# First chunk's projection alone with banks of its own, and a new order of the last chunks' work

## The chip, the cores and the metric

One core of a Trainium2 chip. The metric is the device time of one execution, in microseconds. Its engines are TensorE (PE; weight loads PEld), VectorE (DVE), ScalarE (ACT), GpSimd (POOL) and SyncE (SP, which issues the DMAs). Each engine works through a queue of its own in program order; between engines there are only semaphores.

## What is computed

A transformer block over 2048 tokens of 128 features: linear attention with a second-order Taylor feature map, layer norm, a routed mixture of experts in two layers (12 experts, top 3), layer norm.

```python
q, k, v = (x @ W for W in (Wq, Wk, Wv))       # 16 heads, features 16, values 64
qf, kf = taylor_exp(q), taylor_exp(k)         # [1, x / d^(1/4), vec(x x^T) / (sqrt(2) sqrt(d))]
A = tril(einsum('bhnf,bhmf->bhnm', qf, kf))
y = einsum('bhnm,bhme->bhne', A, v)
z = 1.0 / (einsum('bhlf,bhlf->bhl', qf, cumsum(kf, axis=2)) + EPS)
x = layernorm(x + (y * z[..., None]).reshape(b, l, -1) @ Wo)
xa = x @ P_w.T
C1, C2, C3 = (top3_softmax(xa @ U.T) for U in (U1, U2, U3))
h = gelu(sum_e C1[:, e] * (x @ W1[e].T))      # exact gelu
y = sum_e C2[:, e] * (h @ W2[e].T) + C3 @ b2
out = layernorm(x + y)
```

## The kernel before

The tokens are 16 chunks of 128 (NCH), four to a group of 512 columns (GRP, CPG). `chunk(k)` is written out for each engine: chunk k is attended, chunk n = k + 1 is prepared (features, scores, keys, values), and chunk c = k - 1 goes through the experts (LAG = 1). Ahead of the loop chunk 0 is prepared; behind it, with f = 14 and g = 15, a tail written out by hand finishes attention of chunk 15 and the experts of chunks 14 and 15. Every order is the program order of a queue.

Names. `project_unit(U)` (L228) makes one of four units (q0, q1, k0, k1) of a whole group, 512 columns; VectorE's `take_query_unit` (L784) and ScalarE's `take_unit` (L553) copy it to `qk`. Units 0 to 3 stand ahead of chunk 0, unit 4 and unit 5 in chunk 0 (unit 5 at its very end), and each later one in a chunk of its own. `query_features` (L244, matmuls at L266), `query_rest` (L270, L277) and `scores` (L281, L288) follow; `query_squares` (L566, L570), `rest_squares` (L574) and `score_squares` (L579, L583) on ScalarE and `mask_scores` (L804, L808) on VectorE take their results. Scores, features, keys (bank A), values (banks C and B) and unit copies share the four PSUM banks `abcd`; `s01` holds the growing state, `ef` the attention result and, for a time, expert results. Keys and values are `in_parts` products (L294 to L296, three matmuls each: high by high, low by high, high by low). `key_diagonal` (L813, VectorE), `key_products` (L1056, GpSimd) and `key_constant` (L685, ScalarE) complete the key features; `attend` (L313) uses them, `grow_state` and `grow_delta` (L354, L368) add them to the state, `add_delta` (L828) is VectorE's part of that. `normalize` (L791), `turn_y` (L383), `project_y` (L393), `add_residual` (L839), `deviation` (L1070, GpSimd) and `norm` (L848) lead to the chunk's first layer norm; `turn_x1` (L404), `route` (L412), `find_tops`, `choose`, `routing_sum` (L859 to L880), `routing_mix` (L1098) to the routing weights; `first`, `first_mult`, `first_products`, `first_sum` (L417, L895, L631, L902), `gelu`, `turn`, `hidden_low`, `bias2`, `second`, `second_mult`, `second_products`, `second_sum` (L440, L922, L659, L928) to the experts' result, and `output_stats` (L935), `output_deviation` (L1076, GpSimd), `output` (L670) to the last layer norm and the DMA out.

Expert weights come as float32 into `w_raw` and are split into high and low parts: w1 in chunk 0 by ScalarE (L624) and VectorE (L882), w2 by GpSimd (L1108) at the end of its chunk 0, after w2 was loaded over w1 in the same tensor (the DMA at L219 waits for w1's low parts). The first group of xT (512 columns) is loaded for itself, ahead of the rest.

## Time and profile before

| | us |
|---|---|
| median of 3 runs | 417.2 (415.93 to 417.47) |
| profiled execution | 415.11 |
| its span in the profile | 413.3 |
| busy in it: PE, PEld | 372.7, 282.9 |
| busy in it: DVE, ACT, POOL | 270.6, 266.2, 137.2 |

The profile is of one execution. Its times count from the start of the span; 1.8 us of the execution lie outside it. TensorE is busy 90% of the span, in the loop nearly all of it; the ends of matmuls are modelled. "Granted clock" is the share of TensorE's full clock of 2.4 GHz that it was given in a stretch; 0.50 is its lower level of 1.2 GHz. In a timeline, rows of like instructions are merged (x8), and the idle time stands before the row with what ended it.

### The profile page before, as it was taken

To read this page: it belongs to the slowest core of one execution; us is meant where nothing else is said; L and a number is where in the kernel's file an instruction comes from. 1 tells how busy PE (TensorE), PEld (TensorE's weight loads), DVE (VectorE), ACT (ScalarE), POOL (GpSimd) and SP (SyncE) were. 2 spreads that over 40 slices of the span, in tenths; PEclk is the share of its full clock that TensorE was granted. 3 is DMA by queue.
4 is the path that set the end of the run, shared out by engine and by line. 5 is a ranking of instruction groups with operands and counts; after the bars stand their busy time and mean duration, and the time that the engine had idled before them with its cause. 6 is when DMAs were issued, how large, how long until landed. Compare 5 with 4: busy or idle time off the path is not lost.

```text
span 413.3 us, 13227 instructions
## 1 busy us (share of the span) xinstructions
PE 372.7 (90%) x5519; PEld 282.9 (68%) x5519; DVE 270.6 (65%) x662; ACT 266.2 (64%) x531; POOL 137.2 (33%) x239
## 2 busy tenths in 40 slices
PE   5489799999999999999999999999999999997633
PEld 2257577777777777777777687777777777876521
DVE  3364157686767677686767677686767676776453
ACT  2466276767767677767777687667677676864431
POOL 2042905233151616233251616242251616102110
PEclk9688699999999999999999999999999999999866
DMA  8602000000000000000000000000000000000000
GB/s 256 189 2 78 2 4 1 3 9 3 8 2 2 10 2 8 3 7 3 8 4 8 2 3 8 2 8 4 9 2 10 2 2 10 2 8 8 0 6 6
DMA packets 5265, 7.26 MB, mean 18 GB/s; under 512 B 652, under 2 KB 3928, under 8 KB 5208
## 3 DMA queue, kind: packets, MB, share of 16 engines
q1 hardware_dynamic: 5208, 6.44, 5.0%
q8 instruction: 44, 0.72, 0.8%
q14 instruction: 13, 0.11, 0.1%
HBM read 5.39 MB, written 1.05 MB: 16 GB/s over the span
## 4 chain that ended last, share of the span: by engine, by line
PE 76%; ACT 14%; DVE 5%; issue 3%; POOL 1%; DMA 1%; SPq 0%; POOLq 0%; DVEq 0%; ACTq 0%
PE ef L337 8%; PE s L363 7%; PE ef L400 7%; PE ef L340 7%; PE abcd L294 6%; PE abcd L288 5%; PE abcd L296 4%; PE abcd L295 4%; PE abcd L266 4%; ACT prod L639 4%; ACT L621 4%; PE abcd L235 4%; PE ef L349 3%; PE ef L294 2%; ACT yT L600 2%
## 5 line engine op out<-in xcount | busy, mean ns | idle before, releaser
L1068 POOL TENSOR_TENSOR kf<-k 128x1088 f32<-128x1088 f32 x30 | 66.7, 2246 | 15.4 <-ACT k L681 14.9
L337 PE MATMUL ef<-st,qf 128*64 128x66 f32 x960 | 61.5, 227 | 2.2 <-issue 0.5
L340 PE MATMUL ef<-v,at 128*64 128x66 f32 x1024 | 62.6, 225 | 0.0
L337 PEld LDWEIGHTS ef<-st,qf 128*64 128x64 f32 x960 | 51.2, 140 | 8.1 <-issue 7.4
L340 PEld LDWEIGHTS ef<-v,at 128*64 128x64 f32 x1024 | 53.3, 140 | 0.1
L570 ACT ACTIVATE qf<-abcd,cst 128x1024 f32<-128x1024 f32 x32 | 33.9, 1111 | 26.1 <-PE abcd L266 26.1
L808 DVE SCALAR_TENSOR_TENSOR at<-abcd,cst 128x1024 f32<-128x1024 f32 x32 | 38.7, 1224 | 15.3 <-ACT abcd L583 15.3
L1073 POOL TENSOR_TENSOR ve<-mv,cst 128x1 f32<-128x1 f32 x16 | 3.1, 192 | 118.5 <-DVE mv L846 118.5
L583 ACT ACTIVATE abcd<-abcd,cst 128x1024 f32<-128x1024 f32 x32 | 34.5, 1083 | 11.3 <-PE abcd L288 11.3
L363 PEld LDWEIGHTS s<-v,kf 128*64 128x64 f32 x840 | 28.6, 138 | 18.5 <-issue 16.7
L890 DVE TENSOR_TENSOR prod<-ef,mix_all 128x512 f32<-128x512 f32 x29 | 20.1, 693 | 32.0 <-PE ef L296 32.0
L621 ACT ACT_TABLE_LOAD x31 | 39.8, 1283 | 1.3 <-PEq L1184 0.7
L588 ACT ACTIVATE v<-abcd 128x512 f32<-128x512 f32 x32 | 19.2, 601 | 26.8 <-PE abcd L296 26.7
L363 PE MATMUL s<-v,kf 128*64 128x66 f32 x840 | 34.9, 229 | 0.0
L400 PEld LDWEIGHTS ef<-wo_sb,yT 128*128 128x128 f32 x256 | 29.9, 192 | 6.2 <-issue 5.3
L400 PE MATMUL ef<-wo_sb,yT 128*128 128x128 f32 x256 | 32.9, 282 | 0.7 <-ACT yT L600 0.7
L890 DVE TENSOR_TENSOR prod<-abcd,mix_all 128x512 f32<-128x512 f32 x35 | 24.0, 691 | 14.0 <-PE abcd L296 12.7
L933 DVE TENSOR_REDUCE x_all<-prod 128x128 f32<-128x1792 f32 x16 | 32.2, 2011 | 0.1
L908 DVE TENSOR_REDUCE hsum<-prod 128x128 f32<-128x1536 f32 x16 | 28.1, 1753 | 0.5
L294 PE MATMUL abcd<-wkv_hi,x_hi 128*128 128x512 f32 (+1 forms) x47 | 21.9, 466 | 2.6 <-DVE at L808 2.5
L594 ACT ACTIVATE st<-s 128x455 f32<-128x455 f32 x30 | 16.1, 538 | 11.0 <-PE s L363 11.0
L801 DVE TENSOR_TENSOR yn<-ef,rden 128x512 f32<-128x512 f32 x32 | 22.1, 691 | 1.1
(132 smaller groups left out, 806.0 us busy)
## 6 DMA issues: line engine op xcount, KB each, us to landing
out<-x_all SPq DMA_DIRECT2D x16, 64.0 KB, 1.5
xT_all<-xT SPq DMA_DIRECT2D x1, 768.0 KB, 7.2
w_raw<-w1T SPq DMA_DIRECT2D x1, 768.0 KB, 4.3
w_raw<-w2T SPq DMA_DIRECT2D x1, 768.0 KB, 5.3
w_raw<-wkv SPq DMA_DIRECT2D x1, 640.0 KB, 5.1
wo_sb<-wo SPq DMA_DIRECT2D x1, 512.0 KB, 8.8
wqk_sb<-wqk SPq DMA_DIRECT2D x1, 256.0 KB, 2.7
xT_all<-xT SPq DMA_DIRECT2D x1, 256.0 KB, 3.1
```

What stands on the lines that cost most here:

```text
L294: nc.tensor.matmul(dst, xp_hi[:], w_hi[:, cols], start=True, stop=False)
L337: nc.tensor.matmul(ef[half, p, c:c + VW], qf[k % 2][:, h, half], st[:, h, :], start=first, stop=False, skip_group_check=True)
L340: mm = nc.tensor.matmul(ef[half, p, c:c + VW], at[:, h, half], v1[:, h, :], start=first and not k, stop=True, skip_group_check=True)
L363: mm = nc.tensor.matmul(s01[half, b, c:c + VW], kf[:, h, half], v1[:, h, :], start=(k == 0 and h == HPB * b), stop=True, skip_group_check= ...
L400: mm = nc.tensor.matmul(EB[:, 0:D], yT[:, j, :], wo_sb[:, j, :], start=(j == 0), stop=(j == NH * DV // P - 1))
L570: nc.scalar.activation(qf[n % 2][:, 8 * p:8 * p + 8, :], abcd[:, 2 * p:2 * p + 2, :].rearrange("p g (j n) -> p (g j) n", j=4), ACT.Square, ...
L583: nc.scalar.activation(pair, pair, ACT.Square, bias=one_col, scale=0.25).then_inc(sq_ready, 1)
L621: nc.scalar.activation(table_out[:, loads[0]:loads[0] + 1], table_probe[:], function)
L808: nc.vector.scalar_tensor_tensor(out=at[:, heads, :], in0=abcd[:, 2 * p:2 * p + 2, :].rearrange("p g (j n) -> p (g j) n", j=4), scalar=1.0 ...
L890: return nc.vector.tensor_tensor(prod[:, 2 * u:2 * u + 2].rearrange("p a d b -> p a b d"), src[:].rearrange("p (a b d) -> p a b d", a=2, b=2),
L933: nc.vector.reduce_sum(x1_all[:, c], prod2[:].rearrange("p a d b -> p d a b"), AX_XY).then_inc(y_ready, 1)
L1068: nc.gpsimd.tensor_tensor(out4, here, ahead, ALU.mult).then_inc(kp_ready, 1)
```

## The change

Head. The first load of xT has 128 columns instead of 512; units 0 to 3 are projected for chunk 0 alone, 128 columns each (`project_first`, `take_first`). The other 384 columns of the group follow in chunk 0 between `attend(0, 0)` and `query_features(1)` (`project_rest`, `take_rest`). Keys and values of chunk 0 go to banks of `s01` and `ef` (KEY_BANK, VALUE_BANKS) and don't wait for the masked scores; values stand ahead of keys. Unit 4 goes to `bank[1]` in chunk 0, between `attend(0, 1)` and `turn_y`; unit 5 to B where unit 4 was. The routers' product stands in chunk 0, and `grow_state(0, 0)` is not split there. The w1 casts go from ScalarE and VectorE to GpSimd, into its chunk 0 ahead of `deviation(0)`, with w2's behind them; w2 has a tensor of its own, and its load and that of x stand behind w1's on SP. `x1T` has two chunks instead of all.

Tail. `second_sum` can be made in two halves of the columns. TensorE: `turn_y(g, 0)` stands ahead of `attend(g, 1)`, `turn_x1(g)` ahead of `bias2(f)`, `route(g)` behind a third of `second(f)`. VectorE: the sum and statistics of chunks 13 and 14 stand behind work of the next chunk, in halves. ScalarE: `take_turned_x1(g)` and `routing_exp(g)` ahead of `second_products(f)`, outputs of 13 and 14 later. GpSimd: `output_deviation` of 13 and 14 behind `routing_mix(g)`. The last chunk's results have other banks.

```diff
-        FIRST_BANKS = [(C, FB, B)] * (NCH - 2) + [(C, DB, B), (B, C, EB)]
-        SECOND_BANKS = [(DB, EB, C)] * (NCH - 2) + [(C, DB, B), (EB, B, DB)]
+        FIRST_BANKS = [(C, FB, B)] * (NCH - 2) + [(C, DB, B), (bank[0], bank[1], EB)]
+        SECOND_BANKS = [(DB, EB, C)] * (NCH - 2) + [(C, DB, B), (bank[0], DB, B)]
-        TURN_Y_BANKS = [(A, EB)] * NCH
+        KEY_BANK = [bank[0]] + [A] * (NCH - 1)
+        VALUE_BANKS = [(EB, bank[1])] + [(C, B)] * (NCH - 1)
+        TURN_Y_BANKS = [(A, EB)] * (NCH - 1) + [(A, bank[0])]
...
-                sp.dma_start(xT_all[:, 0:GRP], xT[:, 0:GRP]).then_inc(in_qk, 16)
+                sp.dma_start(xT_all[:, 0:P], xT[:, 0:P]).then_inc(in_qk, 16)
...
                 sp.dma_start(w_raw[:], w1T).then_inc(in_w1, 16)
-                sp.wait_ge(w1_lo_ready, NU)
-                sp.dma_start(w_raw[:], w2T).then_inc(in_w2, 16)
+                sp.dma_start(x_all[:], x.rearrange("(c p) d -> p c d", p=P)).then_inc(in_x, 16)
+                sp.dma_start(w2_raw[:], w2T).then_inc(in_w2, 16)
...
+                def project_first(u, dst):
+
+                    if u == 0:
+                        pe.wait_ge(in_qk, 32)
+                    nc.tensor.matmul(dst[:, 0:P], wqk_sb[:, u], xT_all[:, 0:P], start=True, stop=True).then_inc(unit_done, 1)
+
+                def project_rest(u, dst):
+
+                    if u == 0:
+                        pe.wait_ge(in_xT, 16)
+                    nc.tensor.matmul(dst[:, P:GRP], wqk_sb[:, u], xT_all[:, P:GRP], start=True, stop=True).then_inc(unit_done, 1)
+
                 def wait_qk(n):
 
                     G = n // CPG
-                    pe.wait_ge(qk_ready_v, 2)
-                    pe.wait_ge(qk_ready, 2 + 4 * G)
+                    pe.wait_ge(qk_ready_v, 3 if n else 2)
+                    pe.wait_ge(qk_ready, 5 + 4 * G if n else 2)
...
                     attend(k, 0)
+                    if k == 0:
+                        for u in range(4):
+                            if u % 2 == 0:
+                                pe.wait_ge(at_ready, u // 2 + 1)
+                            project_rest(u, abcd[:, u])
                     query_features(n)
-                    grow_state(k, 0, range(0, 3))
+                    if k:
+                        grow_state(k, 0, range(0, 3))
                     attend(k, 1)
+                    if k == 0:
+                        project_unit(4, bank[1])
...
-                    grow_state(k, 0, range(3, HPB))
+                    grow_state(k, 0, range(3 if k else 0, HPB))
...
-                    if k == 0:
-                        pe.wait_ge(kd_ready, 2)
-                        project_unit(5, A)
...
-                for U in range(4):
-                    project_unit(U, abcd[:, U])
+                for u in range(4):
+                    project_first(u, abcd[:, u])
                 query_features(0)
                 query_rest(0)
                 scores(0)
-                keys(0)
                 values(0, 0)
                 values(0, 1)
+                keys(0)
...
                 attend(g, 0)
                 pe.wait_ge(v_ready, 2 * g + 2)
-                first(f, 2)
                 pe.wait_ge(prod2_v, 2 * f)
                 pe.wait_ge(prod2_a, f)
+                first(f, 2)
                 first(f, 0)
+                pe.wait_ge(z_ready, g)
+                turn_y(g, 0)
                 attend(g, 1)
                 first(f, 1)
-                pe.wait_ge(z_ready, g)
-                turn_y(g, 0)
                 turn_y(g, 1)
-                pe.wait_ge(yt_ready, 2 * g + 2)
                 project_y(g)
+                pe.wait_ge(prod1_v, 2 * f + 2)
                 turn(f)
+                turn_x1(g)
                 bias2(f)
                 pe.wait_ge(prod1_a, f + 1)
                 second(f, 2)
-                pe.wait_ge(prod1_v, 2 * f + 2)
+                route(g)
                 second(f, 1)
                 second(f, 0)
-                turn_x1(g)
-                route(g)
                 first(g, 2)
...
                 score_squares(0, 0)
+                act.wait_ge(init_g, N_INIT_G)
+                take_values(0, 0)
                 score_squares(0, 1)
+                take_values(0, 1)
                 take_keys(0)
-                take_values(0, 0)
-                take_values(0, 1)
+                take_rest(1)
+                take_rest(2)
+                take_rest(3)
                 key_constant(0)
...
-                second_products(f)
                 take_turned_x1(g)
                 routing_exp(g)
+                second_products(f)
...
+                take_hidden(g)
+                output(f - 1)
+                second_products(g)
                 output(f)
-                take_hidden(g)
-                second_products(g)
                 output(g)
...
                     normalize(k, 0)
+                    if k == 0:
+                        take_query_unit(0, 5, slice(P, GRP))
+                        key_diagonal(0)
...
-                second_sum(f - 1)
-                output_stats(f - 1)
                 take_routes(f)
                 find_tops(f)
                 normalize(g, 0)
                 choose(f)
                 routing_sum(f)
+                second_sum(f - 1, 0)
                 normalize(g, 1)
                 first_mult(f, 0)
                 first_mult(f, 1)
                 first_sum(f)
                 add_residual(g)
+                second_sum(f - 1, 1)
                 norm(g)
                 hidden_low(f)
                 add_bias2(f)
-                second_mult(f, 1)
-                second_mult(f, 0)
                 take_routes(g)
                 find_tops(g)
                 choose(g)
-                second_sum(f)
-                output_stats(f)
+                second_mult(f, 1)
                 routing_sum(g)
+                second_mult(f, 0)
                 first_mult(g, 0)
                 first_mult(g, 1)
                 first_sum(g)
+                output_stats(f - 1)
+                second_sum(f, 0)
                 hidden_low(g)
+                second_sum(f, 1)
                 add_bias2(g)
                 second_mult(g, 1)
+                output_stats(f)
                 second_mult(g, 0)
                 second_sum(g)
                 output_stats(g)
...
                     take_x(k + 1)
+                    if k == 0:
+                        for u in ORDER:
+                            first_weights(u)
+                        for u in ORDER2:
+                            second_weights(u)
...
-                output_deviation(f - 1)
                 x1_low(f)
...
                 routing_picks(g)
+                routing_mix(g)
+                output_deviation(f - 1)
                 output_deviation(f)
-                routing_mix(g)
                 output_deviation(g)
```

## Rows read from the trace of the kernel before

**Rows 1.** Windows of 12 us: busy of PE, PEld, DVE, ACT, POOL; PEclk, DMA, GB/s.

```profile
40.00:52.00 12.00, 9.35 (x91) 6.86 (x90) 3.60 (x14) 3.71 (x10) 11.18 (x12) 0.72 0.01 1
64.00:76.00 12.00, 11.86 (x172) 8.47 (x168) 7.88 (x25) 6.95 (x18) 6.54 (x8) 1.00 0.01 2
```

**Rows 2.** Windows of 1 us, TensorE alone, in the head.

```profile
14.00:15.00 1.00, 0.12 (x19) 0.54 0.88 131
24.00:25.00 1.00, 1.00 (x28) 0.84 0.07 16
31.00:32.00 1.00, 1.00 (x48) 0.57 0.00 0
45.00:46.00 1.00, 0.84 (x9) 0.50 0.00 0
```

**Rows 3.** Timeline, head up to chunk 0: start, us, engine, line, operation, [idle before <- releaser].

```profile
4.29 5.15 PE L235 MATMUL abcd<-xT_all,wqk_sb 128*128 128x512 f32 x8 [4.29 <-DMA xT_all<-xT]
...
6.48 2.73 DVE L788 TENSOR_SCALAR qk<-abcd,cst 128x512 f32<-128x512 f32 x4 [5.63 <-PE abcd L235]
...
10.18 1.14 PE L266 MATMUL abcd<-qk,cst 32*128 32x512 f32 x8 [0.73 <-issue]
...
15.04 2.09 PE L288 MATMUL abcd<-qk 32*128 32x256 f32 x16 [0.92 <-ACT qx L577]
17.20 2.09 ACT L583 ACTIVATE abcd<-abcd,cst 128x1024 f32<-128x1024 f32 x2 [2.21 <-PE abcd L288]
...
20.73 0.79 PE L294 MATMUL abcd<-wkv_hi,x_hi 128*128 128x512 f32 x1
...
24.15 1.22 PE L340 MATMUL ef<-v,at 128*64 128x66 f32 x32
...
25.30 1.14 PE L266 MATMUL abcd<-qk,cst 32*128 32x512 f32 x8
```

**Rows 4.** Page, DMA: rate in the 40 slices; one load, KB, us to landing.

```profile
GB/s 256 189 2 78 2 4 1 3 9 3 8 2 2 10 2 8 3 7 3 8 4 8 2 3 8 2 8 4 9 2 10 2 2 10 2 8 8 0 6 6
...
xT_all<-xT SPq DMA_DIRECT2D x1, 256.0 KB, 3.1
```

**Rows 5.** Views of single lines, L235 and L606: ns min/median/max, then start times.

```profile
L235 PE MATMUL abcd<-xT_all,wqk_sb x32: 590/592/1223, 4.3 to 273.6; 128*128 128x512 f32 x32
...
L606 ACT ACTIVATE x1T_all<-abcd x16: 277/278/278, 45.6 to 390.1; 128x128 f32<-128x128 f32 x16
```

**Rows 6.** Timeline, rest of chunk 0 and start of chunk 1.

```profile
30.72 0.51 PE L277 MATMUL abcd<-qk,cst 32*32 32x128 f32 x32 [0.95 <-ACT yT L600]
...
42.11 0.42 DVE L826 TENSOR_TENSOR kf<-kdiag,abcd 128x256 f32<-128x256 f32 x1
...
43.75 1.27 ACT L563 ACTIVATE qk<-abcd,cst 128x512 f32<-128x512 f32 x2 [1.53 <-PE abcd L235]
...
45.16 0.45 PE L410 MATMUL abcd<-cst,x_all 128*128 128x128 f32 x1 [1.45 <-ACT qk L563]
```

**Rows 7.** Timeline, GpSimd's products and weight casts, and one VectorE copy.

```profile
21.46 4.46 POOL L1068 TENSOR_TENSOR kf<-k 128x1088 f32<-128x1088 f32 x2 [14.94 <-ACT k L681]
...
22.68 1.15 DVE L995 COPY z_all<-sent_sb 128x240 f32<-128x240 f32 x1
...
44.33 0.61 POOL L1113 CAST w_hi<-w_raw 128x512 fp32r<-128x512 f32 x1
45.03 1.27 POOL L1115 TENSOR_TENSOR w_lo<-w_raw,w_hi 128x512 fp32r<-128x512 f32 x1
```

**Rows 8.** Timeline, tail.

```profile
374.17 0.47 PE L294 MATMUL abcd<-w_hi,x1T_hi 128*128 128x512 f32 x1 [1.68 <-POOL x1T_lo L1106]
...
392.15 2.01 DVE L933 TENSOR_REDUCE x_all<-prod 128x128 f32<-128x1792 f32 x1
...
395.95 0.25 POOL L1101 TENSOR_TENSOR mix_all<-ex,wr 128x36 f32<-128x36 f32 x1
...
397.56 1.75 DVE L908 TENSOR_REDUCE hsum<-prod 128x128 f32<-128x1536 f32 x1
```

More of the change, by code:

```diff
@@ L414, in route @@
                     pe.wait_ge(x1t_ready, k + 1)
[L415 removed]
+                    nc.tensor.matmul(A[:, P:P + NR * NE], x1T[:, k % 2], route_w[:], start=True, stop=True).then_inc(z_done, 1)
                 def first(c, u):
@@ L461, in chunk @@
                     turn_y(k, 1)
+                    if k == 0:
+                        pe.wait_ge(in_routers, 16 * 3)
+                        nc.tensor.matmul(FB[:, 0:NR * NE], pw_sb[:], uT_sb[:], start=True, stop=True).then_inc(rw_done, 1)
                     pe.wait_ge(yt_ready, 2 * k + 1)
@@ L563, in take_unit, with take_first, take_rest @@
                             last = nc.scalar.activation(qk[G % 2][:, 2 * u + e, :], src[:], ACT.Copy, scale=parity[e])
+                        last.then_inc(qk_ready, 1)
+                def take_first(u):
+                    act.wait_ge(unit_done, u + 1)
+                    nc.scalar.activation(qk[0][:, 2 + u, 0:P], abcd[:, u, 0:P], ACT.Copy).then_inc(qk_ready, 1)
+                def take_rest(u):
+                    act.wait_ge(unit_done, 4 + u + 1)
+                    if u >= 2:
+                        nc.scalar.activation(qk[0][:, 2 + u, P:GRP], abcd[:, u, P:GRP], ACT.Copy).then_inc(qk_ready, 1)
+                    else:
+                        for e in range(2):
+                            last = nc.scalar.activation(qk[0][:, 2 * u + e, P:GRP], abcd[:, u, P:GRP], ACT.Copy, scale=parity[e])
                         last.then_inc(qk_ready, 1)
@@ L701, in chunk @@
                         load_table(ACT.Gelu)
-                    if k == 0:
-                        for u in range(NU):
-                            expert_weights_high(u)
                     if k:
                         first_products(c)
+                    if k == 0:
+                        take_unit(4, bank[1])
                     take_turned_y(k, 0)
@@ L926, in second_mult, with second_sum @@
                       .then_inc(prod2_v, 1)
-                def second_sum(c):
+                def second_sum(c, half=None):
+                    cols = slice(0, D) if half is None else slice(half * D // 2, (half + 1) * D // 2)
                     dve.wait_ge(prod2_v, 2 * c + 2)
```

131 lines of the change are left out of this document (58 added, 73 removed).

## The prediction

> **What bounds the kernel now.** I read the windows of 12 us first. In the loop TensorE is busy 11.86 of 12 us at granted clock 1.00, so a microsecond saved in front of the loop or behind it reaches the end whole, and inside the loop the other engines' order wins nothing [rows 1]. From 40 to 52 us it is busy 9.35 of 12 at a mean clock of 0.72 [rows 1]. The windows of 1 us say where the clock goes: it falls in the window from 14 us, after a pause of TensorE, is back from 24, falls again from 31 and is down at 45 [rows 2]. Then the timeline of the head and of the tail, read together with the chain of waits: there the engines take turns. The first group's projection starts at 4.29 and takes 5.15; chunk 0 begins at 24.15 [rows 3], and chunk 1 stands behind a ScalarE copy. In the tail a chain of VectorE, GpSimd and ScalarE decides, up to 413.3. So the change is costed as two chains, head and tail, whose gains add.
>
> **Head, up to the first features.** TensorE waits for wqk and 512 columns of xT, until 4.29 [rows 3]. The second load falls from 256 KB to 64 KB; it took 3.1 us in all [rows 4]. Bounds on this gain: 0 (all of it latency) and 0.9; I take 0.6, as 192 KB less at the 256 GB/s of the first slice [rows 4] would be 0.75. Start: 3.7. The eight projection matmuls took 5.15 for 512 columns, the first ones twice as long as the median (1223 ns against 592) [rows 3, 5]. At that slow pace 128 columns cost 8 x 0.21 = 1.7. Units are copied by four VectorE operations, 2.73 for 512 columns, and by ScalarE, where 128 columns take 278 ns [rows 3, 5]; I put VectorE at the same. The last copy ends some 0.8 after TensorE, and the features start at 3.7 + 1.7 + 0.8 = 6.2 instead of 10.18 [rows 3]: gain 4.0. These matmuls took 1.14, with 5 us of TensorE's work in front of them; now it is 1.7. I expect the slow pace still, a loss of 1.1 (bounds 0 and 1.3). Gain so far: 2.9. The Trainium skill (TensorE: Matmul & The Clock Gate, section "The HAM clock gate") says that the default state is throttled and that activity releases it; the 1223 against 592 ns agree, and the rule speaks against a shortened projection, as the slow time moves on to the next matmuls. By it too this term is 2.9, and 4.0 without it.
>
> **Values, keys and the rest of the group.** Before, keys and values wait for the masked scores, whose banks they use: ScalarE starts to square at 17.20, the first values run at 20.73, chunk 0 starts at 24.15, 6.95 after the squaring [rows 3]. In banks of their own the values follow the scores at once: 1.6 + 1.3 + 0.6 at half clock, 3.5 in all, with squares, masks and copies beside it. Gain 3.4, total 6.3, chunk 0 at 17.8. What was left out of the projection comes back here: after the first attention half (1.22 [rows 3]) four units of 384 columns at 0.65 each, and the copies. ScalarE takes u = 1 to 3 (1.0 + 0.5 + 0.5, by columns from 278 ns), the first 1.5 after the attention's end; VectorE does normalize (1.1), the copy of u = 0 (1.05, by columns from its 2.73) and key_diagonal (1.3). The features of chunk 1 wait for both, so they start about 4.95 after chunk 0 does, where it was 1.15 (25.30) [rows 3]. That gives back 3.8: total 2.5, features at 22.75. TensorE's queue is in order: attend(0,1), unit 4 and the turns stand behind that wait, and VectorE's normalize(0,1) behind these. This is the dearest term, and its clock is open: full if it rises during the values, as it had risen from 24 after keys and values [rows 2]; at half the units cost 2.6 more.
>
> **Rest of chunk 0.** ScalarE loses three w1 casts and gets unit 4, 1.27 as unit 5 now [rows 6]; GpSimd makes the casts instead. The rest of the features (30.72 [rows 6]) keep their distance within 0.3: total 2.8. scores(1) ran at half clock, which fell at 31 after TensorE had paused, 0.95 of it at the end [rows 2, 6]. Unit 4 now fills that pause; I take full clock, 1.05 less (half of scores(0)'s 2.09 [rows 3]; bounds 0 and 1.05): total 3.85. VectorE's key_diagonal(1) ends at 42.5 [rows 6], now at 38.7. Unit 5 no longer stands behind it: its matmul and copy held chunk 1 until 45.16 [rows 6], 2.6 after that point. Chunk 1 begins at 38.75: gain 6.4.
>
> **Chunk 1's clock.** A mean of 0.72 over 12 us [rows 1] is 12 x 0.28 / 0.5 = 6.7 us at half clock, worth 3.3 at most. This fall followed the pauses round unit 5. Without them I take 2.6 of it (bounds 0 and 3.3). Head: 6.4 + 2.6 = 9.0.
>
> **Queues that steps are moved past.** On GpSimd six pairs of weight casts now stand ahead of deviation(0) and key_products(1). A pair is 0.61 + 1.27, three of each run 1.9 apart, VectorE idle [rows 7]: 11.4. With key_products(0) (4.46 [rows 7]), x's parts and deviation itself, rs(0) is ready 17.5 after the keys' copy, near 36.2. VectorE asks for it after add_delta(0), near 37.2. Cover: 1.0; beyond it each microsecond is lost, as norm(0), key_diagonal(1) and turn_x1(0) queue there. On SP x goes behind w1, which waits for VectorE's wkv parts near 9, and w2 no longer waits for w1_lo. The three are 2.6 MB, some 10 us at 256 GB/s [rows 4], so in by 22: x is needed at 34, w2 on GpSimd at 29. Nothing, unless one comes over 7 late.
>
> **Tail.** Before, first(14,2) starts at 374.17, 1.68 late, because x1_low stood on GpSimd behind output_deviation(13), and that behind second_sum(13) [rows 8]. Now TensorE goes from attention straight into first, 1.7 sooner; turn_y(15,0), 0.45, then stands ahead of attend(15,1): gain 1.2. project_y's first half overlaps the second copy, and norm(15) comes 1.5 sooner, near 383.4; half a second_sum lies beside GpSimd's deviation. From there: turn_x1(15) and the bias 1.3, one second product at half clock 1.6, route and its copy 0.6, tops and choice 1.4, picks, sum and mix 1.4: routing's weights near 389.7, where second_sum(14) (2.01 at 392.15) and its statistics held them until 395.95 [rows 8]. The other second products and three first products end near 391.2; ScalarE (exp, second products, table, first products, 4.0 in all) at 391.8. first_sum(15) starts at 392.0 instead of 397.56 [rows 8]: gain 5.5. Behind it the chain is as long as before. Its VectorE waits take in output_stats(13) (0.55) and half of second_sum(14) (1.0): 1.55 against the 1.6 until hidden_low(15) is wanted, so that cover is nearly zero; the other half ends before the first product of the last chunk; output_stats(14) stands between two products that come 1.3 apart, with 0.7 of work. If all covers fail: 0.3. ScalarE's two outputs wait in gaps too. Tail 5.5, bounds 4.0 (half clock through first(15)) and 7.0 (no clock loss in second(14)).
>
> **Sum.** 9.0 + 5.5 = 14.5 on a span of 413.3: 398.8. The profiled execution took 415.1, 1.8 outside the span, so 400.6; the median of the runs is 417.2, 2.1 above the profiled one, and I carry that over: **402.7**.
>
> **Rivals.** (1) Low clock in chunk 0: TensorE's pause before the features of chunk 1, about 1.2, is followed by a fall as at 31. Then the rest of the projection, the features, unit 4 and scores(1) run at half, 2.6 + 1 to 2.5 more: 406 to 408. For it: the falls of the head followed such pauses; against: otherwise TensorE works through chunk 0. (2) GpSimd late by 1 to 2 beyond its cover, with a pause for the clock: 404 to 406. For: cover of 1.0 in a sum of 17.5; against: no VectorE operation there is long. (3) The head does not hold: the rest of the projection gives all back and chunk 1 starts at the low clock; only the tail counts, 411 to 412. (4) Slower: casts on GpSimd and VectorE's reads exclude each other in chunk 0. A VectorE copy of 240 columns took 1.15 beside key_products, while one of 512 columns takes 0.68 [rows 3, 7]. If the casts stretch from 11.4 to 2.4 times (26.9: cover 1.0 plus 14.5) the whole gain is gone; at three times, 34, the result is 402.7 + 34 - 11.4 - 1.0 = 424. Against: key_products itself was not stretched in that collision. The Trainium skill (SBUF — State Buffer, "Who interferes with whom") has the rule: the two share a port pair under an exclusive lock, and whichever issues second blocks until the other ends; the slow copy agrees. By it GpSimd waits only for VectorE's few operations of certain forms, which is rival 2's size. (5) That the change does not do what it says: each queue's program order excludes it.
>
> **Chances.** Forecast, 399 to 404.5: 0.64. Rival 1: 0.17. Rival 2: 0.10. Rival 3: 0.05. Rival 4: 0.04. The range 399.0 to 408.5 holds the first three, less their edges: 0.85. A measurement here tells 0.5%, 2.1 us, from no change: faster 0.92, same 0.03, slower 0.05.
>
> **What would show it.** Right: first features near 6.2, values directly behind scores, chunk 0 near 18, features(1) near 22.8, turn_x1(0) near 39 with clock 1.00 behind it, the loop's chunks unchanged; first_sum(15) 5.5 sooner against the loop's end. Wrong: clock 0.5 between 20 and 35; norm(0) waiting for GpSimd's rs; weight casts over 2 us a pair; VectorE busy when hidden_low(15) or the last products come.

## The result, and the profile after

| | before | after |
|---|---|---|
| median of the runs, us | 417.19 (415.93 to 417.47) | 400.22 (399.35 to 401.56) |
| profiled execution, us | 415.11 | 399.35 |
| its span, us | 413.3 | 397.5 |

The ratio of the two is 0.9602, with a 95% interval of 0.9566 to 0.9638: 4.0% faster. 402.7 us was predicted.

The page of the kernel after: its span, and TensorE's busy tenths and granted clock in 40 slices.

```profile
span 397.5 us, 13268 instructions
...
PE   4888999999999999999999999999999999999762
...
PEclk9999999999999999999999999999999999999986
```

The granted clock shows 9 in every slice but the last two; but up to 18.25 us, most of the first two slices, this trace holds no record of the clock, and the view shows full there (more on this in the last section). In the first slice and the last two TensorE is busy least, so head and tail are still what is left.

The timeline of the head, after (start, us, engine, line, operation, idle before); it answers to [rows 3, 6].

```profile
3.60 2.08 PE L239 MATMUL abcd<-xT_all,wqk_sb 128*128 128x128 f32 x8 [3.60 <-DMA xT_all<-xT]
...
6.43 2.09 PE L272 MATMUL abcd<-qk,cst 32*128 32x512 f32 x8 [0.75 <-DVE qk L808]
...
12.48 2.09 PE L294 MATMUL abcd<-qk 32*128 32x256 f32 x16 [0.91 <-ACT qx L604]
...
14.50 0.80 PE L300 MATMUL ef<-wkv_hi,x_hi 128*128 128x512 f32 x1
...
18.00 1.25 PE L348 MATMUL ef<-v,at 128*64 128x66 f32 x32
...
23.07 1.14 PE L272 MATMUL abcd<-qk,cst 32*128 32x512 f32 x8 [1.03 <-DVE kf L846]
...
29.62 1.15 PE L294 MATMUL abcd<-qk 32*128 32x256 f32 x16
...
35.84 0.56 POOL L1095 TENSOR_TENSOR rs<-ve,cst 128x1 f32<-128x1 f32 x1
...
37.17 0.40 DVE L871 TENSOR_SCALAR x_all<-ef,mv,rs 128x128 f32<-128x128 f32 x1
...
38.41 0.42 DVE L846 TENSOR_TENSOR kf<-kdiag,abcd 128x256 f32<-128x256 f32 x1
...
38.98 0.30 PE L416 MATMUL abcd<-cst,x_all 128*128 128x128 f32 x1 [1.28 <-DVE kf L846]
```

The features start at 6.43 instead of 10.18, but take 2.09 instead of 1.14; the values stand directly behind the scores; chunk 0 starts 6.15 sooner (18.00 for 24.15). The features of chunk 1 come only 2.23 sooner (23.07 for 25.30), as the rest of the group's projection and the copies stand before them: what the head had won is mostly given back here, and won again by 38.98, where `turn_x1(0)` starts 6.18 sooner (45.16 before). The scores of chunk 1 now take 1.15. `norm(0)` (37.17) finds GpSimd's `rs`, the result of `deviation(0)`, 0.77 old.

Windows of 1 us and of 12 us, TensorE's columns as in [rows 2] and all engines as in [rows 1].

```profile
22.00:23.00 1.00, 0.03 (x1) 1.00 0.00 0
...
31.00:32.00 1.00, 1.00 (x11) 1.00 0.00 0
...
45.00:46.00 1.00, 1.00 (x33) 1.00 0.07 16
```

```profile
40.00:52.00 12.00, 11.41 (x221) 8.95 (x219) 5.17 (x22) 7.06 (x14) 2.94 (x8) 1.00 0.01 4
```

In the windows from 31 and 45 us, in which the clock had fallen before [rows 2], it is full, and it stays so behind the pause at 22. The window from 14, the other one of [rows 2], lies ahead of this trace's first record of the clock; the matmuls there ran at half pace. From 40 to 52 us TensorE is busy 11.41 at 1.00, where it was 9.35 at 0.72 [rows 1]. From `turn_x1(0)` to `turn_x1(1)` it is 23.30 us instead of 25.79. From there to `turn_x1(14)` nothing changes (297.90 and 297.94).

The timeline of the tail, after; it answers to [rows 8].

```profile
363.79 0.50 PE L300 MATMUL abcd<-w_hi,x1T_hi 128*128 128x512 f32 x1
...
374.44 0.41 DVE L871 TENSOR_SCALAR x_all<-ef,mv,rs 128x128 f32<-128x128 f32 x1
...
375.58 0.50 PE L300 MATMUL abcd<-w_hi,hT_hi 128*128 128x512 f32 x1
...
376.99 0.63 PE L301 MATMUL abcd<-w_lo,hT_hi 128*128 128x512 f32 x1
...
379.31 0.25 POOL L1122 TENSOR_TENSOR mix_all<-ex,wr 128x36 f32<-128x36 f32 x1 [0.51 <-DVE wr L900]
...
382.63 1.75 DVE L922 TENSOR_REDUCE hsum<-prod 128x128 f32<-128x1536 f32 x1
...
386.55 0.53 PE L300 MATMUL abcd<-w_hi,hT_hi 128*128 128x512 f32 x1
...
391.23 2.02 DVE L950 TENSOR_REDUCE x_all<-prod 128x128 f32<-128x1792 f32 x1
```

From `turn_x1(14)` (360.22) to the end of the span, which the page gives to 0.1 us, it is 37.28 us instead of 44.45. Put beside that start, the first products of chunk 14 come 1.75 sooner, `norm(15)` 1.86, the routing's weights of chunk 15 8.0 and `first_sum(15)` 6.3. Behind it another 0.9 is won, as the clock is full up to the first second product of chunk 15; before, that stretch had half clock from its start.

The three parts give the whole difference of the spans: 6.18 + 2.49 + 7.17 = 15.8.

### The profile page after: what moved, and what is told of

The parts are those of the page before. It is cut to its first block, busy times and chain, and to the rows that moved or that the text cites. A ratio compares the mean times of both kernels' runs of the same rounds, so it can differ in the third digit from the quotient of the medians.

```text
span 397.5 us, 13268 instructions
## 1 busy us (share of the span) xinstructions
PE 367.0 (92%) x5527; PEld 280.5 (71%) x5527; DVE 267.8 (67%) x663; ACT 265.7 (67%) x533; POOL 142.8 (36%) x245
## 4 chain that ended last, share of the span: by engine, by line
PE 78%; ACT 13%; DVE 5%; issue 3%; DMA 1%; POOL 0%; SPq 0%; POOLq 0%; DVEq 0%; ACTq 0%
PE ef L345 8%; PE s L371 8%; PE ef L408 7%; PE ef L348 7%; PE abcd L300 6%; PE abcd L272 5%; PE abcd L294 5%; PE abcd L302 4%; PE abcd L301 4%; ACT L648 4%; ACT prod L659 4%; PE ef L357 3%; PE ef L300 3%; PE abcd L232 2%; PE abcd L387 2%
## 5 line engine op out<-in xcount | busy, mean ns | idle before, releaser
L345 PE MATMUL ef<-st,qf 128*64 128x66 f32 x960 | 59.9, 224 | 2.1 <-issue 0.4
L348 PE MATMUL ef<-v,at 128*64 128x66 f32 x1024 | 61.2, 222 | 0.0
L345 PEld LDWEIGHTS ef<-st,qf 128*64 128x64 f32 x960 | 50.2, 137 | 7.7 <-issue 6.9
L348 PEld LDWEIGHTS ef<-v,at 128*64 128x64 f32 x1024 | 52.3, 138 | 1.0 <-issue 1.0
L371 PEld LDWEIGHTS s<-v,kf 128*64 128x64 f32 x840 | 28.1, 137 | 17.8 <-issue 16.0
L615 ACT ACTIVATE v<-abcd 128x512 f32<-128x512 f32 x30 | 18.0, 601 | 25.0 <-PE abcd L302 24.9
L950 DVE TENSOR_REDUCE x_all<-prod 128x128 f32<-128x1792 f32 (+1 forms) x18 | 32.5, 1805 | 0.0
L904 DVE TENSOR_TENSOR prod<-abcd,mix_all 128x512 f32<-128x512 f32 x33 | 22.8, 692 | 9.7 <-PE abcd L302 9.6
L659 ACT ACTIVATE prod<-abcd,mix_all 128x128 f32<-128x128 f32 x60 | 17.3, 379 | 6.5 <-issue 3.8
```

What stands on the lines that cost most here:

```text
L345: nc.tensor.matmul(ef[half, p, c:c + VW], qf[k % 2][:, h, half], st[:, h, :], start=first, stop=False, skip_group_check=True)
L348: mm = nc.tensor.matmul(ef[half, p, c:c + VW], at[:, h, half], v1[:, h, :], start=first and not k, stop=True, skip_group_check=True)
L371: mm = nc.tensor.matmul(s01[half, b, c:c + VW], kf[:, h, half], v1[:, h, :], start=(k == 0 and h == HPB * b), stop=True, skip_group_check= ...
L659: last = nc.scalar.activation(prod1[:, EU + j // 2, :, j % 2], src[:, j * D:(j + 1) * D], ACT.Copy, scale=mix_all[:, c, 0, 2 * EU + j:2 * ...
L904: return nc.vector.tensor_tensor(prod[:, 2 * u:2 * u + 2].rearrange("p a d b -> p a b d"), src[:].rearrange("p (a b d) -> p a b d", a=2, b=2),
```

## The experiments

Two kernels split the change: the head alone, and the tail alone. Their edits are the parts of the diff ahead of the prediction.

```diff
 # e1: head as after; tail as before, with its banks
-        FIRST_BANKS = [...] + [(C, DB, B), (bank[0], bank[1], EB)]
+        FIRST_BANKS = [...] + [(C, DB, B), (B, C, EB)]
 # e2: head as before; tail as after
-        KEY_BANK, VALUE_BANKS, project_first, project_rest, ...
```

> The changed head with the old tail (and the old banks of the last two chunks). Theory: head and tail are two chains with the loop, bound by TensorE, between them, so their gains add. The trace after has chunk 15's first matmuls... measured from the transpose of chunk 14's first norm, at 360.2 us where it was at 368.9: head 8.6 us, tail 7.2. So this kernel gains 8.6 on 417.2: 408.6 us, and its tail from that transpose to the end of the span is 44.4 us as before. Rival: the loop or the tail takes part of the head's gain back (the last chunks are bound by another engine that does not start sooner): 411 or more.

> The old head with the new tail. Theory: the tail's gain is its own, 7.2 us: 410.0 us, and from the transpose of chunk 14's first norm to the end of the span it takes 37.3 us. I had forecast 5.5 (411.7). Rival: part of the tail's 7.2 us belongs to TensorE's clock, which depends on how the stretch happens to lie: then the tail comes out between 38 and 39.5 us here, 411 to 412.

The head alone: 407.28 us beside 415.54 (ratio 0.9782, 0.9741 to 0.9824), `turn_x1(14)` at 360.25, the same as in the whole change. Its tail took 45.6 us in the trace where 44.4 were expected, so the old tail is not of one length either. The tail alone: 409.33 (0.9841, 0.9811 to 0.9871), 37.56 us from `turn_x1(14)` to the end, against 37.28; but the traced execution, 406.2 us, is the shortest of its kernel. The parts add: 0.9782 x 0.9841 = 0.963, against 0.960, well within the intervals. So head and tail can be looked at one by one.

**Where w2's casts stand.** They are moved on GpSimd from ahead of `deviation(0)` to behind `key_products(1)`, where they stood before.

```diff
                     if k == 0:
                         for u in ORDER:
                             first_weights(u)
-                        for u in ORDER2:
-                            second_weights(u)
...
                         key_products(k + 1)
+                    if k == 0:
+                        for u in ORDER2:
+                            second_weights(u)
```

> As the changed kernel, but GpSimd splits w2 behind deviation(0) and key_products(1), not ahead of them. Theory: the six pairs of casts end 0.8 us before VectorE asks for rs(0), so taking three pairs (5.7 us) away from that place changes nothing: 400.2 us within 0.5, and norm(0) stands at 37.2 us as before. Rival: GpSimd's queue bounds norm(0), and this is faster by 1 us or more.

404.28 us beside 415.54 (0.9731, 0.9700 to 0.9762): slower than the whole change by some 5 us, which neither theory nor rival had. `turn_x1(0)` is at 38.52, so GpSimd's earlier `rs` wins less than 0.5 there, but chunk 1 takes 28.91 us instead of 23.30. Its timeline, and windows of 1 us:

```profile
47.10 0.25 POOL L1110 TENSOR_TENSOR ex<-z_all,top_all 128x36 f32<-128x36 f32 x1
...
48.62 0.25 POOL L1122 TENSOR_TENSOR mix_all<-ex,wr 128x36 f32<-128x36 f32 x1 [0.51 <-DVE wr L900]
...
49.67 0.80 PE L300 MATMUL abcd<-w_hi,x1T_hi 128*128 128x512 f32 x1 [3.61 <-ACT qf L597]
```

```profile
48.00:49.00 1.00, 0.00 (x0) 0.84 0.00 0
...
50.00:51.00 1.00, 1.00 (x3) 0.50 0.00 0
```

GpSimd comes to the routing of chunk 0 only behind the casts, at 47.10; ScalarE's queue waits for that with its exp, and the squares of the features of chunk 2, which is prepared there, stand behind it. TensorE pauses 3.61 us before the first expert product, and the clock falls to 0.50 in the pause (0.84 in the window from 48). In the kernel before, the same casts stood at the same place (44.33 [rows 7]), but attention of chunk 1 ran at half clock beside them, and so the wait was covered. The gain in chunk 1 needs both, the full clock (e5, below, loses 1.9 of it without) and another place for w2.

**How much cover `norm(0)` has.** Three pairs of casts more on GpSimd, whose results nobody reads, behind w1's.

```diff
                             first_weights(u)
+                        for u in ORDER:
+                            cols = slice(u * EU * D, (u + 1) * EU * D)
+                            step(nc.gpsimd.tensor_copy(spare[:, 0], w_raw[:, cols]))
+                            step(nc.gpsimd.tensor_tensor(spare[:, 1], w_raw[:, cols], spare[:, 0], ALU.subtract))
```

> As the changed kernel, with three more pairs of weight casts on GpSimd (into a spare tile that nobody reads) ahead of deviation(0): 5.7 us more in its queue. Theory (cover): in the changed kernel rs(0) is ready at 36.4 us and VectorE takes it at 37.2, so the cover is 0.8 us and the rest, 4.9 us, is lost in front of chunk 1; TensorE's pause there may bring the low clock back in chunk 1, up to 2.5 us more. So 5 to 7.5 us slower than the changed kernel, 405 to 407.7 beside a kernel before of 417.2. Rival: GpSimd's place there has more cover than that: within 2 us of the changed kernel.

407.14 us beside 416.52 (0.9771, 0.9748 to 0.9794). In its timeline `rs` is 6.11 later than in the changed kernel (41.95 for 35.84), `norm(0)` 5.37 and `turn_x1(0)` 5.36:

```profile
41.95 0.55 POOL L1096 TENSOR_TENSOR rs<-ve,cst 128x1 f32<-128x1 f32 x1
...
42.54 0.41 DVE L872 TENSOR_SCALAR x_all<-ef,mv,rs 128x128 f32<-128x128 f32 x1 [5.37 <-POOL rs L1096]
...
44.34 0.44 PE L417 MATMUL abcd<-cst,x_all 128*128 128x128 f32 x1 [6.73 <-DVE kf L847]
```

So 0.75 of the 6.11 was cover, and each microsecond beyond it is lost one for one; chunk 1 then adds 1.9 more, as its clock falls. Each pair of casts took 1.91, as in [rows 7]; in the changed kernel VectorE worked 4.59 of the 11.51 us of the six pairs beside them.

**Units 4 and 5 where they were.** 

```diff
                     attend(k, 1)
-                    if k == 0:
-                        project_unit(4, bank[1])
...
-                        if unit_chunk(U) == k and U != 4:
+                        if unit_chunk(U) == k and U != 5:
...
                         second(c, 0)
+                    if k == 0:
+                        pe.wait_ge(kd_ready, 2)
+                        project_unit(5, A)
```

> As the changed kernel, but units 4 and 5 stand where they stood before: unit 4 behind keys(1), unit 5 at the end of chunk 0. Theory: unit 5's matmul and copy hold chunk 1 by 2.6 us, and TensorE's pauses (ahead of the rest of the features, and round unit 5) bring the low clock back, 1.05 us in scores(1) and 2.4 us in chunk 1: 400.2 + 2.6 + 3.4 = 406.2 us less up to 1 us as ScalarE has one copy less in the middle: 405 to 406, with matmuls of chunk 1 at half pace. Rival: only the place in the queue costs, not the clock: 402 to 403.

403.49 us beside 415.54 (0.9701, 0.9673 to 0.9729), or 404.7 on the 417.2 that the expectation counts with, between theory and rival. `turn_x1(0)` is 1.97 later, behind ScalarE's copy of unit 5 again, and chunk 1 takes 1.5 more, as the clock falls soon after its start (at 42.7):

```profile
29.10 1.15 PE L294 MATMUL abcd<-qk 32*128 32x256 f32 x16
...
40.95 0.30 PE L418 MATMUL abcd<-cst,x_all 128*128 128x128 f32 x1 [1.45 <-ACT qk L576]
```

The scores of chunk 1 still take 1.15, without unit 4 before them. Before, TensorE's pause there ended with ScalarE's copy of yT [rows 6], which stood behind 1.67 us of w1 casts (from 28.52); these are gone from ScalarE in e7 too, and its `query_rest` (27.67) has no idle time before it. In the changed kernel, with unit 4 there, 0.63 us are left of the pause.

**The split of the first projection by itself.** First, two waits that the change has and needn't: the features of chunk 1 wait for `key_diagonal(0)`, and w2's casts stand ahead of `deviation(0)`. In e6 the one is dropped (a wait for `at_ready`, which orders the bank, takes its place) and the others come behind `routing_mix(0)` in chunk 1. In e3 the group is then loaded and projected whole, ahead of chunk 0, as before; the banks of its own for keys and values and all else stay.

```diff
 # e6
                     if n:
-                        pe.wait_ge(kd_ready, n)
+                        if n > 1:
+                            pe.wait_ge(kd_ready, n)
+                        pe.wait_ge(at_ready, 2 * n)
...
                         routing_mix(c)
+                    if k == 1:
+                        for u in ORDER2:
+                            second_weights(u)
 # e3, on top of e6
-                for u in range(4):
-                    project_first(u, abcd[:, u])
+                for U in range(4):
+                    project_unit(U, abcd[:, U])
...
-                            project_rest(u, abcd[:, u])
```

> As the changed kernel, with w2's casts in chunk 1 behind routing_mix(0), where neither norm(0) nor chunk 1's routing queues behind them, and with the features of chunk 1 no longer waiting for key_diagonal(0) (its keys have a bank of their own). Theory: the features of chunk 1 then wait for ScalarE's last unit copy only, ending at 22.6 us: 0.4 us sooner than 23.07, all of which reaches the end: 0.4 us faster than the changed kernel, and chunk 1 takes 23.3 us as there, where the run with w2 behind key_products(1) took 28.9. Rival, from that run: GpSimd is busy round chunk 1 wherever w2 stands: 2 us or more slower.

> As the run without the key wait, but the first group is projected whole, 512 columns, as before the change; keys and values keep their own banks. It asks what the split alone is worth. Theory, by my own terms: the split wins 2.8 us until ScalarE's first squares (11.44 before, 8.65 after) and gives back 3.4 in chunk 0 (four units and their copies), so the whole group is as fast or up to 0.6 us faster than the run without the key wait. Rival: the split is what wins, and this is 2 us or more slower than that run.

e6: 398.93 us beside 416.52 (0.9578, 0.9552 to 0.9603), the features of chunk 1 at 22.37, `turn_x1(0)` at 38.30, 0.68 sooner than in the changed kernel; chunk 1 takes 23.29, so w2's casts cost nothing in their new place. e3: 400.09 (0.9591, 0.9559 to 0.9623), features of chunk 0 at 11.53, chunk 0 at 20.99, features of chunk 1 at 23.15, `turn_x1(0)` at 39.10. The timelines, e6 first:

```profile
22.37 1.14 PE L274 MATMUL abcd<-qk,cst 32*128 32x512 f32 x8 [0.66 <-issue]
...
38.30 0.30 PE L418 MATMUL abcd<-cst,x_all 128*128 128x128 f32 x1 [1.30 <-DVE kf L848]
```

```profile
23.15 1.14 PE L278 MATMUL abcd<-qk,cst 32*128 32x512 f32 x8 [1.00 <-DVE at L826]
...
39.10 0.30 PE L422 MATMUL abcd<-cst,x_all 128*128 128x128 f32 x1 [1.27 <-DVE kf L844]
```

By the split the features of chunk 0 come 5.2 sooner, chunk 0 3.2, and only 0.8 of it is left at the features of chunk 1 and at `turn_x1(0)`; the theory (e3 as fast or up to 0.6 faster) and its rival (2 or more slower) both missed. The intervals of e6, e3 and the changed kernel overlap, so these sizes rest on the traces; there the changed head itself stands at 38.64 to 38.98 (e8, e9 and the changed kernel). The banks, the casts' move and the queues' order together bring nearly all of the head's gain, and no run takes the banks and w1's casts apart; the split by itself gives back most of what it wins.

**The rest of the group in TensorE's pauses.** On top of e6: columns 128 to 512 are loaded behind the constants, projected between features, their rest and scores of chunk 0 in banks of `s01` and `ef`, and copied by VectorE there.

```diff
+                sp.dma_start(xT_all[:, P:GRP], xT[:, P:GRP]).then_inc(in_rest, 16)
                 sp.dma_start(wkv_sb, wkv).then_inc(in_kv, 16)
...
                 query_features(0)
+                project_rest(0, bank[0])
+                project_rest(1, bank[1])
                 query_rest(0)
+                project_rest(2, EB)
                 scores(0)
+                project_rest(3, FB)
```

> As the run without the key wait, but the other 384 columns are loaded by themselves behind the constants and projected where TensorE waits for ScalarE in the preparation of chunk 0: units 0 and 1 behind query_features(0), 2 behind query_rest(0), 3 behind scores(0), in the free banks of s01 and ef, copied by VectorE, which is idle there. Theory: what the split gave back in chunk 0 (3.8 us by the forecast) is then hidden: the features of chunk 1 follow the first attention half near 19 us instead of 23.07, and the result is 3 to 4.5 us faster than the changed kernel. Rival: the four units delay the chain of chunk 0 where they stand (1.3 us each at half clock), and no more than 1 us is won.

394.94 us beside 416.52 (0.9492, 0.9454 to 0.9529): faster than both kernels. Its timeline:

```profile
6.81 2.09 PE L279 MATMUL abcd<-qk,cst 32*128 32x512 f32 x8 [1.09 <-DVE qk L813]
...
8.83 2.93 PE L250 MATMUL s<-xT_all,wqk_sb 128*128 128x384 f32 x4
...
13.31 1.15 PE L301 MATMUL abcd<-qk 32*128 32x256 f32 x16
...
17.32 1.16 PE L355 MATMUL ef<-v,at 128*64 128x66 f32 x32 [0.27 <-DVE at L843]
...
19.36 1.14 PE L279 MATMUL abcd<-qk,cst 32*128 32x512 f32 x8 [0.89 <-DVE at L843]
```

The pauses between features and scores are filled by matmuls at half pace, the clock is recorded as full from 12.13 on (18.25 in the changed kernel), and the scores run in 1.15 where the changed kernel had 2.09; the features of chunk 1 come 3.71 sooner than there, and `turn_x1(0)` at 35.28 3.70 sooner. Of this 0.7 is e6's, on which the edit stands; beside e6 it is 3.0, and beside e3, without the split, 3.8. Nothing of the group is left for chunk 0, so the four units and their copies give nothing back there.

**The tail's halves and order.** e8 makes both sums whole at the places of their first halves. e9 has the second products of chunk 14 and their sum, whole, ahead of `routing_sum(15)`. Both stand on the changed kernel.

```diff
 # e8
-                second_sum(f - 1, 0)
+                second_sum(f - 1)
...
-                second_sum(f, 0)
+                second_sum(f)
 # e9
                 second_mult(f, 1)
-                routing_sum(g)
                 second_mult(f, 0)
+                second_sum(f)
+                routing_sum(g)
...
-                second_sum(f, 0)
...
-                second_sum(f, 1)
```

> On top of the changed kernel: second_sum of the last two chunks in one piece, at the places of the first halves (before: its two halves of about 1.0 us stand apart). Theory (the halves matter where VectorE has no cover left): second_sum(13) in one piece ends about 0.25 us after turn_y's second half is wanted, so +0.25; second_sum(14) in one piece ends 1.0 later than the point at which hidden_low(15) is wanted, so +1.0. From turn_x1(14) to the end 38.4 to 38.6 us where the changed kernel has 37.3; about 401.4 us beside 417.2 before. Rival (the order of the tail does all, the halves nothing): under 0.3 us.

> On top of the changed kernel: VectorE does the second products of chunk 14 and their sum, whole, ahead of routing_sum(15), as far as the order of before had it, with all else of the tail as changed. Theory (the order on VectorE is what held the routing's weights): the weights come 3.2 us later, at 382.8 instead of 379.6 counted as in the changed kernel's trace; first_sum(15) then starts about 1.6 later (the other second products and statistics are out of its way), and up to 1 more if TensorE's longer pause lowers the clock: 38.9 to 39.9 us from turn_x1(14) to the end instead of 37.3, 401.8 to 402.8 us. Rival (this order is worthless, the last chunk's products or ScalarE decide): within 0.3 us of the changed kernel.

e8: 401.15 us beside 416.50 (0.9633, 0.9611 to 0.9656). The first sum costs 0.1 at `norm(15)`. The second one holds `hidden_low(15)`:

```profile
386.18 0.28 DVE L929 TENSOR_TENSOR hT_lo<-ef,hT_hi 128x128 fp32r<-128x128 f32 x1
```

ScalarE's part for it (`cT`) ended at 385.21, so VectorE came 0.9 late or more, and with the longer pause the clock is half from the bias on: 38.9 us from `turn_x1(14)` to the end, 1.6 more than in the changed kernel. e9: 401.21 us (0.9638, 0.9616 to 0.9661). The routing's weights and `first_sum(15)`, VectorE's and GpSimd's rows:

```profile
382.38 0.24 POOL L1121 TENSOR_TENSOR mix_all<-ex,wr 128x36 f32<-128x36 f32 x1 [3.62 <-DVE wr L900]
...
383.98 1.75 DVE L922 TENSOR_REDUCE hsum<-prod 128x128 f32<-128x1536 f32 x1
```

Beside `turn_x1(14)` at 359.74 the weights come 3.55 later than in the changed kernel and `first_sum(15)` 1.83; behind it 0.85 more is lost at half clock: 39.96 us to the end, 2.7 more. The order on VectorE was what held the weights. But the same tail without these edits takes 36.8 to 39.4 us, by where the clock falls (next section), so 1.6 and 2.7 are not the edits' prices. Beside traces in which the clock falls within 0.2 us of the same places, e12 for e8 and e5 for e9, e8's tail is 1.0 longer and e9's 2.1, with the weights 3.0 later and `first_sum(15)` 1.83. The medians tell both kernels from the changed one only by 1.3 and 1.5 us, with intervals that touch its own (0.9566 to 0.9638); the sizes rest on the traces.

**The clock's share.** e12 puts three matmuls on a tile of ones round the first projection, on top of e10. e13 puts more of them in the tail's pauses and moves two steps of chunk 1's key diagonal on VectorE. Nobody reads their sums.

```diff
 # e12
+                pe.wait_ge(warmed, 1)
+                nc.tensor.matmul(FB[:], warm[:, 0:P], warm[:], start=True, stop=True)
+                nc.tensor.matmul(FB[:, 0:P], warm[:, 0:P], warm[:, 0:P], start=True, stop=True)
                 for u in range(4):
                     project_first(u, abcd[:, u])
+                nc.tensor.matmul(FB[:, 0:2 * P], warm[:, 0:P], warm[:, 0:2 * P], start=True, stop=True)
 # e13, on top of e12; key_sums: ksum and kdiag of key_diagonal
                     add_residual(k)
+                    if k == 0:
+                        key_sums(1)
                     add_delta(k)
...
                 turn(f)
+                nc.tensor.matmul(A[:, 2 * P:4 * P], warm[:, 0:P], warm[:, 0:2 * P], start=True, stop=True)
...
                 first(g, 1)
+                for _ in range(4):
+                    nc.tensor.matmul(A[:, 2 * P:4 * P], warm[:, 0:P], warm[:, 0:2 * P], start=True, stop=True)
```

> On top of the kernel with the rest of the group projected in TensorE's pauses (394.9 us): three matmuls on a tile of ones whose sums nobody reads, two ahead of the first projection matmul and one behind the four, so that TensorE does not wait idle before the features. Theory (the slow pace of the first matmuls comes from the idle start): projection's matmuls at half their 0.21 us, features(0) 1.14 instead of 2.09 us and the rest units at the full pace: chunk 0 starts 1.0 to 1.5 us sooner, 393.4 to 393.9 us. Rival (what follows waits for VectorE's and ScalarE's copies and loads, or the pace stays slow): 0 to 0.3 us.

> On top of the kernel with the rest of the group in TensorE's pauses and the warm start (394.8 us), two edits that lie apart. (a) Head: the first two steps of chunk 1's key diagonal (0.42 us each) stand ahead of add_delta(0) on VectorE, in the 1.10 us in which it waits there for TensorE. Theory (this chain of VectorE ends last before turn_x1(0)): turn_x1(0) at 33.2 instead of 34.15. Rival (norm(0) or the delta decides anyway): 34.1. (b) Tail: matmuls on the tile of ones, whose sums nobody reads, in TensorE's four pauses round turn(14) and turn(15): 0.6, 0.9, 2.4 and 0.6 us of work in pauses of 0.9, 1.3, 3.2 and 0.9. Theory (the pauses are what lets the clock fall): all second products at full clock, from turn_x1(14) to the end 35.0 to 35.5 us instead of 37.8 (1.0 less for the products of chunk 14, 0.3 for the bias and 1.8 less for nine matmuls of 0.43 instead of 0.23). Rival (the clock falls here whatever TensorE does, and the filling stands in the way): 37.5 to 38.8. Together 390.8 to 391.6 us by the theories, 394 to 396 by the rivals.

e12: 394.77 us beside 416.50 (0.9484, 0.9462 to 0.9505), by the time no different from e10, as the rival said. Its timeline, head and tail:

```profile
6.98 1.14 PE L280 MATMUL abcd<-qk,cst 32*128 32x512 f32 x8 [1.09 <-DVE qk L818]
...
16.00 1.16 PE L356 MATMUL ef<-v,at 128*64 128x66 f32 x32
...
371.33 0.63 PE L310 MATMUL abcd<-w_hi,hT_lo 128*128 128x512 f32 x1
```

The head did what was expected: features in 1.14, chunk 0 1.32 sooner than in e10, `turn_x1(14)` 1.43 sooner (354.97). The tail gave 1.0 back: there the clock fell at 370, ahead of the second products of chunk 14 (0.63 where full clock shows 0.39), while in the trace of e10 these had run at full clock. The edit does not touch the tail, and TensorE's pauses ahead of that place are as long in both.

e13: 393.10 us beside 416.81 (0.9434, 0.9409 to 0.9460), the fastest of all. Timeline of head and tail, and windows of 1 us in the second products of chunks 14 and 15:

```profile
30.63 0.42 DVE L872 SCALAR_TENSOR_TENSOR kdiag<-abcd,ksum 128x256 f32<-128x256 f32 x1
...
33.32 0.30 PE L424 MATMUL abcd<-cst,x_all 128*128 128x128 f32 x1 [0.41 <-DVE kf L883]
...
367.36 0.60 PE L557 MATMUL abcd<-warm 128*128 128x256 f32 x2
...
373.98 1.89 PE L573 MATMUL abcd<-warm 128*128 128x256 f32 x8
```

```profile
372.17:373.17 1.00, 1.00 (x6) 1.00 0.00 0
...
380.17:381.17 1.00, 1.00 (x6) 1.00 0.25 74
```

`turn_x1(0)` comes 0.83 sooner than in e12, near the theory's 33.2. In the trace all of TensorE's work in the tail runs at full clock, and from `turn_x1(14)` to the end it is 34.93 us, 2.9 less than in e12. In none of the traces with the same tail and its pauses unfilled did the clock stay full through the second products of chunk 15. TensorE's pauses thus have their part in the clock's fall. The filling does not always hold it: of six executions two took 391.0 and 391.3 us at a mean granted clock of 0.993 and 0.994, the profiled one among them, and four took 393.0 to 393.9 at 0.985 to 0.990, where e12's five lay at 0.980 to 0.985. So the median lies between the theories' time and the rivals'.

## Why the prediction was right or wrong, point by point

| step | predicted | measured in the trace |
|---|---|---|
| projection starts; takes; features of chunk 0 | 3.7; 1.7; 6.2 | 3.60; 2.08; 6.43 |
| loss by these features' slow pace | 1.1 | 0.95 (2.09 for 1.14) |
| chunk 0; features of chunk 1 | 17.8; 22.75 | 18.00; 23.07 |
| `rs` ready; VectorE asks for it | 36.2; 37.2 | 36.40; 37.17 |
| `turn_x1(0)`: gain | 38.75: 6.4 | 38.98: 6.2 |
| chunk 1: gain | 2.6 | 2.5 |
| tail: gain | 5.5 | 7.2 |

**The term that was mis-sized is the tail.** "Tail 5.5, bounds 4.0 and 7.0" came out at 7.2, above its upper bound. The routing's weights were expected near 389.7 in the old trace's time and came at 387.9 (`turn_x1(14)` + 19.1). The step that put "one second product at half clock" there failed: all of `second(14, 2)` runs at full clock, and the clock falls only behind it, at 376.65. "Behind it the chain is as long as before" failed too, by 0.9, as the bias of chunk 15 ran at full clock (0.45). Where the clock falls is not settled by the tail's order alone. Nine traces have the same work in the tail (the changed kernel, e2 to e7, e10, e12), and `turn_x1(15)` stands 14.7 us behind `turn_x1(14)` in all of them; yet the clock falls 14.5 to 24.4 us behind `turn_x1(14)`, the routing's weights come at 19.1 to 20.4, and to the end it takes 36.8 to 39.4 us, which is 5.0 to 7.6 less than in the trace before. So the 5.5 was within what this tail wins, and 7.2 is in part the luck of one trace, that of the shortest execution; e2's medians give the tail 6.2.

**The head's two sizes were right, in part by luck, as not every cause was.** "Without them [the pauses round unit 5] I take 2.6" gave chunk 1's gain to the clock alone. e4 has unit 5 moved and loses 5.6 in chunk 1: w2's casts on GpSimd would have taken the place of the low clock. The step "Queues that steps are moved past" looked at what the casts hold up ahead of `deviation(0)` and not at what they held up behind it.

"Unit 4 now fills that pause" was the wrong reason for the scores' 1.15: e7 has it without unit 4, and with unit 4 there 0.63 us of the pause are left. That the pause shrank because ScalarE's casts are gone is likely by e7's rows, but no run moves the casts alone. And by the prediction's terms the split itself would have lost 0.9 at the features of chunk 1 (2.9 won, 3.8 given back); e3 against e6 shows 0.8 won (23.15 against 22.37). What was short there was the first term: in e3 the whole group's projection took 6.27 from 4.52, not 5.15 from 4.29 as in [rows 3], and the split won 5.2 less 0.95 for the slow pace. The clock is recorded as full from 9.73 in e3 and from 7.25 in the kernel before, so part of this is again where it rose.

**The rivals.** (1) TensorE paused 1.03 us before the features of chunk 1, and the clock did not fall; false. (2) The cover was 0.77, and e5 shows that it is lost one for one beyond; true as a mechanism, not reached here. (3) The head's gain came through the loop whole; false. (4) GpSimd's pairs stayed at 1.91 us beside VectorE's work (4.59 of 11.51 us); false. The Trainium skill (SBUF — State Buffer, section "Who interferes with whom") lets GpSimd wait only for VectorE operations of certain forms, and the unchanged 1.91 agree.

On the slow pace, the rule of the Trainium skill (TensorE: Matmul & The Clock Gate, section "The HAM clock gate"), that the throttled state is the default and activity releases it, was counted against this change; 2.09 us for the features, and 1.14 in e12 with matmuls on ones ahead of them, agree.

**The sum.** The forecast was 2.5 us too high: 1.7 by the tail, 1.2 by the carry-over (2.1 us between profiled execution and median were carried over, and it is 0.87), less 0.3 that the head fell short (8.7 for 9.0), which leaves 2.6 in rounded terms.

## What to carry to other kernels

Work that is taken out of a chain's start has to go where the engine waits anyway: put into the next stage, it gave back all but 0.8 us of 5.2 (e6 against e3); put into TensorE's pauses, 3.8 were left (e10 against e3). When a step is moved on a queue, look also at what it stood in front of before; a wait that a low clock had covered comes out when the clock is full. And where a tail of short engine turns ends a kernel, TensorE's pauses there can cost more than their length: filled with matmuls that nobody reads, they kept the clock up in some executions, and won 1.2 of the 2.1 us between e12 and e13 (0.8 are the head's).

## What the runs showed of the hardware that was not expected

The view of the granted clock shows 1.00 also where the trace holds no record of it. In the changed kernel's trace the first record is a rise to full at 18.25 us, and every window before it shows 1.00, even the first, in which TensorE does nothing:

```profile
0.00:1.00 1.00, 0.00 (x0) 1.00 0.00 0
14.00:15.00 1.00, 1.00 (x9) 1.00 0.90 307
```

Yet the scores took 2.09 us at 12.48, and the values' matmuls stood 0.43 apart from 15.09 on. In e10 and e12, whose first records are rises at 12.13 and 5.04, the scores behind them took 1.15. So ahead of the first record the spacing of like matmuls (0.23 or 0.43 us for 512 columns) tells the pace, and not that row.

The clock falls at different places of the same tail: 16.4 us behind `turn_x1(14)` in the changed kernel, 15.3 in e12, in e10 only 24.4, and 14.5 to 24.4 in the nine traces with this tail, though TensorE's pauses up to 14.7 us are the same in all (0.34, 0.88 and 1.33). What decides between these stays open; only that filling the pauses can prevent it was tried.
